# Identity products on TensorE next to seven stage boundaries of a two-layer fused kernel

### What does this kernel compute?

```python
x = _layernorm(x + _L0_attn_ref(x, ...))  # 16 heads read 4 memory banks, mixed by softmax weights, output projection
x = _layernorm(x + _L0_ffn_ref(x, ...))   # 16 experts of width 256, top 2, and 2 shared experts
x = _layernorm(x + _L1_attn_ref(x, ...))  # linear attention: feature map of q and k, KV sums, division, projection
x = _layernorm(x + _L1_ffn_ref(x, ...))   # 64 experts of width 192, grouped top 6, capacity 96, and a shared expert
```

### What was edited?

A helper multiplies the identity (fp32, 128 x 128) by itself, a number of times, into a bank that nobody reads then. It is called at the end of attention 0 (12 times), behind the second group of transposes of the shared experts 0 (12), at the head of the routed experts 0 (14) and ahead of the transposes of their second group (12), ahead of the keys of attention 1 (36) and behind them (12), and ahead of the first gate and up of the routed experts 1 (8). Nothing else is changed.

```diff
+def keep_warm(k, pe, out, times):
+
+    for _ in range(times):
+        pe.matmul(out[:, 0:P], k.ident[:, :], k.ident[:, :], start=True, stop=True)
...
                 schedule(turn_x, query, norms, idle, read, turn_comb, project)
+                keep_warm(k, pe, bank[4], 12)
...
                         mm.then_inc(s_tps, 1)
+                        if n == 1:
+                            keep_warm(k, pe, bank[2], 12)
...
                     pe.wait_ge(s_g[p], 16 * (h + 1))
                     if past(h, p, 2):
                         pe.wait_ge(s_tlo, U * h + p - 1)
+                    if not past(h, p, 2) and past(h, p, 1):
+                        keep_warm(k, pe, bank[4], 12)
                     for b in range(KD):
                         mm = pe.transpose(bank[p % 2][:, b * P:(b + 1) * P], xg[p][:, b * P:(b + 1) * P], k.ident[:, :])
...
+                keep_warm(k, pe, bank[4], 14)
                 for g in range(-1, NG0 + 1):
...
+                keep_warm(k, pe, bank[4], 36)
                 schedule(turn, keys, tile, after_tile=sums)
+                keep_warm(k, pe, bank[4], 12)
...
                     e = U * h + p
+                    if not past(h, p, 1):
+                        keep_warm(k, pe, bank[4], 8)
                     pe.wait_ge(s_wlo, e + 1)
                     pe.wait_ge(s_tlo, e + 1)
```

### Where does the old version spend its time?

How to read it: one execution, slowest core, us unless ns; L and a number is a source line. 1 busy time by engine, 2 the same in 40 slices (tenths; PEclk the granted TensorE clock), 3 DMA queues, 4 the chain that set the end, 5 groups by cost and what they waited for, 6 DMA issues and landing times. The chain is left out here.

```text
span 1546.9 us, 21403 instructions
## 1 busy us (share of the span) xinstructions
PE 1324.4 (86%) x7221; PEld 1102.6 (71%) x7221; DVE 1077.6 (70%) x1816; ACT 738.2 (48%) x1175; POOL 743.9 (48%) x654
## 2 busy tenths in 40 slices
PE   5999859999599999936999789999889899999950
PEld 4787647778477777735999688887667677777740
DVE  5678758442488888865886456776386788888847
ACT  4121023000288888832555344444234688888840
POOL 1445520000488887833664323333055577677734
PEclk9899979999799999977999889999999899999985
DMA  4000031000556567732110000002266899999938
GB/s 171 1 1 28 28 110 33 1 0 0 192 181 222 177 192 244 240 117 58 53 55 1 8 31 1 1 1 103 82 225 248 299 343 335 337 345 337 324 55 326
DMA packets 81894, 212.85 MB, mean 138 GB/s; under 512 B 20432, under 2 KB 23504, under 8 KB 79376
## 3 DMA queue, kind: packets, MB, share of 16 engines
q1 hardware_dynamic: 50160, 133.30, 23.8%
q0 software_dynamic: 31120, 77.38, 17.8%
q10 hardware_dynamic: 528, 1.05, 0.2%
HBM read 208.91 MB, written 46.79 MB: 165 GB/s over the span
## 5 line engine op out<-in xcount | busy, mean ns | idle before, releaser
L66 PE MATMUL bank<-e_w_hi,e_xt_hi 128*96 128x384 f32 (+1 forms) x444 | 169.0, 381 | 3.4 <-DVE e_w_lo L2775 3.4
L68 PE MATMUL bank<-e_w_hi,e_xt_lo 128*96 128x384 f32 (+1 forms) x444 | 161.5, 364 | 0.0
L67 PE MATMUL bank<-e_w_lo,e_xt_hi 128*96 128x384 f32 (+1 forms) x444 | 161.1, 363 | 0.0
L2664 POOL DMA_INDIRECT sums<-e_y,r_target_of x64 | 107.4, 1678 | 74.6 <-DMA sums<-e_y,r_target_of 37.4
L1089 POOL DMA_INDIRECT e_w_raw<-in_w_gate_up,r_load_of x47 | 54.2, 1154 | 177.7 <-issue 177.7
L1214 DVE TENSOR_TENSOR e_w_lo<-e_w_raw,e_w_hi 128x2048 fp32r<-128x2048 f32 x47 | 107.7, 2292 | 33.8 <-ACT e_w_hi L1173 33.8
L231 POOL TENSOR_TENSOR a_read<-a_read_n 128x256 f32<-128x256 f32 x64 | 50.2, 785 | 103.9 <-DVE a_read_n L452 103.9
L1081 POOL DMA_INDIRECT e_xg<-rows,r_token_of x47 | 92.4, 1965 | 14.3 <-issue 14.3
L1795 POOL TENSOR_TENSOR q_g_lo<-q_gf,a_g 128x512 fp32r<-128x512 f32 x32 | 41.6, 1300 | 111.7 <-ACT a_g L1957 111.7
L1173 ACT ACTIVATE e_w_hi<-e_w_raw 128x2048 fp32r<-128x2048 f32 x47 | 89.7, 1909 | 0.0
L66 PE MATMUL bank<-e_w_hi,e_ht_hi 128*96 128x512 f32 (+1 forms) x222 | 87.6, 395 | 2.4 <-DVE e_ht_lo L2787 1.2
(11 more groups left out here) (489 smaller groups left out, 4501.8 us busy)
## 6 DMA issues: line engine op xcount, KB each, us to landing
r_early<-in_w_gate_up SPq DMA_DIRECT2D x38, 768.0 KB, 15.8
r_early<-in_w_down SPq DMA_DIRECT2D x17, 768.0 KB, 11.5
results<-e_y SPq DMA_DIRECT2D x47, 256.0 KB, 3.7
rows<-resid SPq DMA_DIRECT2D x8, 1024.0 KB, 4.5
resid<-in_w_down SPq DMA_DIRECT2D x10, 768.0 KB, 13.2
resid<-in_w_gate_up SPq DMA_DIRECT2D x10, 768.0 KB, 17.4
e_w_raw<-in_w_gate_up SPq DMA_DIRECT2D x10, 768.0 KB, 18.2
r_w_first<-in_w_gate_up SPq DMA_DIRECT2D x6, 768.0 KB, 17.0
```

Of the source, the lines that this page charges most:

```text
L66: pe.matmul(out, a_hi, b_hi, start=start, stop=False)
L67: pe.matmul(out, a_hi, b_lo, start=False, stop=False)
L68: return pe.matmul(out, a_lo, b_hi, start=False, stop=stop)
L2664: pool.indirect_dma_start(k.sums[p % 2], bass.IndirectOffsetOnAxis(k.target_of[:, e:e + 1], 0), y[p][:, :], None, compute_op=ALU.add).then ...
```

### How fast was the old version?

| | |
|---|---|
| median of three runs | 1548.65 us |
| the profiled execution, its time | 1548.81 us |
| its span | 1546.9 us |
| TensorE busy | 1324.4 us (86%) |
| VectorE busy | 1077.6 us (70%) |
| GpSimd busy | 743.9 us (48%) |
| ScalarE busy | 738.2 us (48%) |
| mean granted TensorE clock | 0.933 |

### What was expected?

TensorE was taken to bound most stages, its clock falling to 0.50 in boundary waits. The terms 2.5 - 3 + 0.5 + 1.5 + 1.5 summed to 3 us gained: 1545.6 us, range 1540 to 1550.5 us.

### Faster or slower?

New time over old: 1.0044, so close to no change.

The changed kernel is slower: 1560.03 us median of 14 runs (1553.76 to 1566.83) against 1551.45 us median of 14 runs of the kernel before (1548.64 to 1560.31). The ratio, which is not that of the two medians (they lie 8.6 us apart), is 1.0044, 95% interval 1.0024 to 1.0064, or 6.8 us of 1551.45 (3.7 to 9.9). In a second comparison, beside new runs of the kernel before, it was 1.0032 (1.0004 to 1.0059). The profiled execution took 1556.84 us, its span is 1555.1 us; the mean granted clock rose from 0.933 to 0.941, and TensorE's busy time from 1324.4 to 1351.9 us.

A forecast was written before the change was run, and what follows sets the result against it.

The forecast's parts named there:

- The prediction's own way to the other side: Whole kernel: the clock falls in every wait and only the 12 ahead of the second group's transposes act, giving 1553 us.
- Routed experts 0, forecast 3 us lost: Second group's transposes: 12 products at half clock cost 5.8 us, faster gate and up return about 2.6 us; 3 us lost.
- Shared experts 0, forecast 2.5 us gained: Two calls inside waits: three groups of transposes and some logits should run at full clock, about 2.5 us gained.
- Keys, forecast 0.5 us gained: After the barrier: 36 products take about 12 us of a 21.3 us wait, probably ending too early; 0.5 us gained.
- Queries, forecast 1.5 us gained: Behind the keys: 12 products beside VectorE's work should speed up the stretch at clock 0.50 behind them; 1.5 us gained.
- Head of the routed experts 1, forecast 1.5 us gained: Ahead of the first gate and up: 8 products in a 3.4 us wait may avert the clock's fall; 1.5 us gained.

### Why was the prediction wrong?

The prediction was 3 us faster, 1545.6 us with a range to 1550.5 us; measured was 1.0044 (1.0024 to 1.0064) of the kernel before, 6.8 us slower. The main cause that the runs show is the 12 products between the wait for the second group's rows and their transposes in the routed experts 0. With them the stage's head, from its first transposes of token rows to its first transposes of hidden rows, takes 17.4 to 17.9 us in four traces; without them in that place it takes 13.4 to 13.9 us in seven, about 4.1 us less. In the changed kernel's trace TensorE is then busy for 240 of the next 247 us, so the delay is carried on: from the stage's first transposes to those of the keys it is 289.4 to 290.1 us in the four traces and 285.3 to 285.9 us in the seven. With the last stage cut to 16 of its 64 experts, taking out these 12 products alone made the changed kernel 3.9 us faster (quotient of ratios 0.9971; 3.0 us between the medians), down to the cut kernel before.

The step that failed is the gain: 4.5 us were put for the shared experts 0, the keys and the queries together, and but for 0.6 us in one trace the stage lengths show none of it. The loss at the second group was forecast for the right reason, but at 3 us where it is about 4.1. The prediction's own way to the other side, that the clock falls in every wait and only these 12 act (1553 us), came nearer, though at the head of the routed experts 1 the clock did stay up.

- **Routed experts 0, forecast 3 us lost** by 12 products at half clock ahead of work that was ready, less a faster gate and up. The mechanism was right: the 14 products at the head end too early (404.5 us, with the second rows landing at 415.8 us), the clock is at 0.50 when the 12 begin, and they stand on TensorE's path. They took 5.2 us of it where 5.8 were put, and the transposes and the first gate and up gave back 2.4 us of 2.6. Left out was the order of the other engines: ScalarE waits for the same transposes before it splits the next group's weights, VectorE's part of that, 2.29 us, slides back until it delays the first hidden rows, and TensorE waits 1.2 us more for those. So 5.2 - 2.4 + 1.2 = 4.0 us from landing to hidden rows, not 3. With the same products ahead of the wait the first gate and up ran at full clock, and the head still took 13.4 us, as without any: TensorE then waited 0.97 us for the third group's rows, whose transposes stand ahead of the hidden rows.
- **Shared experts 0, forecast 2.5 us gained** by three groups of transposes and some logits at full clock. This step failed: nothing beyond 0.6 us was gained, and mostly nothing. From the first transposes to the next stage's first transposes it was 195.6 to 196.8 us in seven traces with the two calls and 196.1 to 196.6 us in four without. TensorE's transposes come in eights there. The clock was up for the second and third eight (1.00 in 220 to 225 us), but the fourth waits for ScalarE, and ScalarE for a weight load. ScalarE's copy of those weights in the kernel before, and then in the changed kernel:

```profile
223.63 1.91 ACT L783 ACTIVATE s_w_hi<-s_sraw 128x2048 fp32r<-128x2048 f32 x1
...
223.16 1.91 ACT L792 ACTIVATE s_w_hi<-s_sraw 128x2048 fp32r<-128x2048 f32 x1 [1.20 <-DMA s_sraw<-in_sw]
```

  And TensorE's fourth eight transposes, in the same order:

```profile
226.80 1.97 PE L656 MATMUL bank<-ident,resid 128*128 128x128 f32 x8 [1.37 <-DVE s_xt_lo L982]
...
226.33 1.97 PE L663 MATMUL bank<-ident,resid 128*128 128x128 f32 x8 [2.93 <-DVE s_xt_lo L991]
```

  The stage itself started 0.73 us earlier in the changed kernel's trace, so these transposes stand 13.1 us behind its first ones, against 12.8 us before. The time won turned into a longer wait (2.93 us, 1.37 before), and by its end the clock had fallen again: these transposes took 1.97 us, as before. Half-speed rows were counted as path, though the chain ran through ScalarE and its load.
- **Keys, forecast 0.5 us gained** by filling the wait ahead of them. The 36 products took 10.88 us, TensorE then idled 6.14 us, and the first transposes ran at half clock as before (TensorE's timeline in the changed kernel):

```profile
681.60 10.88 PE L74 MATMUL bank<-ident 128*128 128x128 f32 x72 [4.43 <-PEq L57]
698.63 1.12 PE L1469 MATMUL bank<-ident,resid 128*128 128x128 f32 x4 [6.14 <-DVE resid L112]
```

  They ended too early, as the prediction feared; from its first transposes to its last sums the stage took 183.7 to 185.1 us in seven traces with them and 182.7 to 184.9 us in four without. No gain.
- **Queries, forecast 1.5 us gained** by a faster stretch behind 12 products that fill a wait. The 12 beside VectorE's work end at 888.8 us, the first products follow at 891.38 us, and part of them still ran at half clock (0.69 in 890 to 895 us); 1.0 us was won up to the next wait for VectorE, and half of it went into that wait (1.69 us, 1.20 before). By the end of the shared experts 1 nothing was left: from the first product of the queries to the last stage it is 315.7 to 319.0 us in seven traces with the 12 and 315.5 to 317.7 us in four without.
- **Head of the routed experts 1, forecast 1.5 us gained** by 8 products inside a wait of 3.4 us. Right: 1.9 us. From the stage's first transposes to those of its first hidden rows it is 7.5 to 7.6 us in all eight traces with the 8 products, against 9.3 to 9.4 us in three without.
- **Not in the sum: the body of the routed experts 1**, from the first to the last transposes of its hidden rows. It takes 277.8 us in the trace that the prediction read, and 283.1 to 287.2 us in every other trace of a whole kernel, also in one that had only the 12 products of the routed experts 0. TensorE waits there for gathers that come late; here is the kernel with only those 12, waits of TensorE in the body:

```profile
PE bank L2694 <- DMA e_xg<-rows,r_token_of: 7.0, 10, 1.2
PE bank L2694 <- DMA r_low<-rows,r_token_of: 4.4, 7, 1.2
PE bank L2694 <- DMA r_early<-rows,r_token_of: 1.4, 3, 0.6
```

  In the kernel before the gathers cost TensorE 0.4 us. The trace that the prediction read was thus a short one, while executions of this kernel run from 1548 to 1566 us.

The repaired sum is 4.1 lost less 1.9 gained, about 2 us; the pair with the cut last stage measured 2.6 us. The traces show somewhat more. From the first transposes of the shared experts 0 to those of the last stage it is 990.7 to 991.0 us in three traces with none of the calls in between, 990.6 to 993.3 us in four with the other calls but nothing behind the wait of the second group, 994.0 us with only the 12 there, and 996.4 to 997.4 us in three with all of them. So ahead of the last stage the other calls gain nothing together and may cost about 1 us. With all of them it is 6.2 us more than with none, on average, and less the 1.9 gained that leaves about 4 us.

The whole change measured 6.8 us (3.7 to 9.9), and 5.0 us (0.6 to 9.2) in a second comparison of the same two kernels. Whether the rest comes from the change is not settled. Against it: the body was long also with only the 12 or only the 8 products in the kernel. For it: the kernel without the 12 stayed below 1552.6 us in 3 of 24 runs and the one with them ahead of the wait in 1 of 12, the kernel before beside them in 30 of 58. So the remaining calls may bring a long body on more often, but the ratios of these kernels are 1.0009 to 1.0025 with 1 inside every interval; which calls, and how, was not tried.

### What carries over to other kernels?

Work that is to keep TensorE's clock up should end before the data that the engine waits for has landed. Put it ahead of the wait, where the same 12 products cost nothing here, and not between the wait and the first use, where they cost 4.1 us. Then check that what remains idle behind it is short: 36 products that ended 6.14 us before the next work gained nothing. Half-clock work at a stage's head is worth its excess time only if TensorE is what the next engines wait for; follow the chain to the loads first. A stage whose length swings by several microseconds from run to run has to be cut out, or the kernel read stage by stage, before a change of 0.2% elsewhere can be judged.

### What did the runs show of the hardware?

In all eleven traces the granted clock took one of two levels, 0.50 (1.2 GHz) and 1.00 (2.4 GHz); other values are means over a stretch. One fp32 product of 128 columns left two records and took about 0.44 us at the lower level (5.32 us for 12) and 0.24 us at the upper one (3.36 us for 14). After TensorE had idled 5.89 us the clock was at 0.50; in 415 to 420 us, with the products as the only work from 415.82 us on, it stayed there, and it was 0.92 in the next 5 us. The Trainium skill, "TensorE: Matmul & The Clock Gate", Part 1, says that "the default state is throttled, and activity releases the throttle". The trace agrees, and shows that products whose result nobody reads do it too.

In the body of the routed experts 1 GpSimd takes longer to issue an indirect DMA while VectorE subtracts. Here are the changed kernel's GpSimd and VectorE around two issues:

```profile
1338.15 0.93 POOL L2670 DMA_INDIRECT r_low<-rows,r_token_of  x1 [0.30 <-issue]
1339.69 1.76 DVE L2791 TENSOR_TENSOR e_w_lo<-r_early,e_w_hi 128x1536 fp32r<-128x1536 f32 x1 [0.72 <-ACT e_w_hi L2755]
1339.89 2.87 POOL L2678 DMA_INDIRECT sums<-e_y,r_target_of  x1 [0.81 <-DMA sums<-e_y,r_target_of]
```

Sorted by how long VectorE's subtractions that write e_w_lo overlap them, the 64 scatter-adds of that trace take 1.43 us on average where the overlap is 0.3 us or less (21 of them, none above 1.45 us) and 2.24 us where it is 1.2 us or more (21); the gathers take 0.94 us with 0.3 us or less (20) and 1.74 us with 0.9 us or more (39). In the trace with only the 12 products 41 of the 64 scatter-adds overlapped the subtractions by 1.2 us or more, in the kernel before 13. The Trainium skill, "GPSIMD Engine Reference", section 8 "Key points", says that this engine shares its interfaces to SBUF, the on-chip memory, with VectorE and contends with VectorE instructions that have two SBUF inputs. The subtraction has two, and these durations agree. That the phase between the two engines is what makes the stage's body long or short was not tried.
